# Key and query parts laid out in DRAM one copy per term, and read back in one plain 48-row DMA

## The diff under test

The key parts are stored to DRAM with one copy for each term, as the queries' are, in a layout of their own for each half n and head group h (`k_terms[n, h]` is 48 rows of 8 KB without gaps; `q_terms[h]` 48 rows of 4 KB). Each store now takes 64 rows of `parts`, one for each h. The low part also goes through DRAM. One plain DMA of 48 rows for each n and h then loads all six terms, where three DMAs did. The number of key stores goes from 4 to 12, of query stores from 3 to 6, of loads into `kr` from 12 to 4. The store of the high part of half 1 moves from ScalarE's queue to SyncE's, behind the query loads; a load of a half waits for all its stores.

```diff
--- before.py
+++ after.py
@@ -172,8 +172,8 @@
             return ctx.enter_context(nc.semaphore(name))
 
 
-        k_parts = nc.dram_tensor("k_parts", (NP - 1, 2, 2 * DK, PAIRS * S // 2), bf16, kind="Internal").ap()
-        q_terms = nc.dram_tensor("q_terms", (TERMS, 128, SQ), bf16, kind="Internal").ap()
+        k_terms = nc.dram_tensor("k_terms", (2, 2, TERMS, HALF, S // 2), bf16, kind="Internal").ap()
+        q_terms = nc.dram_tensor("q_terms", (2, TERMS, HALF, SQ), bf16, kind="Internal").ap()
 
         consts = sb("consts", [128, NCONST], fp32)
         strip_eye = sb("strip_eye", [128, 128], bf16)
@@ -263,11 +263,11 @@
         q_first_ready = sem("q_first_ready")
         part_ready = [sem(f"part_ready{p}") for p in range(NP)]
         rest_ready = sem("rest_ready")
-        k_stored = [[sem(f"k_stored{p}_{n}") for n in range(2)] for p in range(NP - 1)]
+        k_stored = [sem(f"k_stored{n}") for n in range(2)]
+        k_low_stored = [sem(f"k_low_stored{n}") for n in range(2)]
         q_stored = [sem(f"q_stored{p}") for p in range(NP)]
         q_loaded = sem("q_loaded")
         k_loaded = [sem(f"k_loaded{n}") for n in range(2)]
-        k_low_loaded = [sem(f"k_low_loaded{n}") for n in range(2)]
         bank_ready = sem("bank_ready")
         bank_free = sem("bank_free")
         max_joined = sem("max_joined")
@@ -315,30 +315,26 @@
 
         def store_queries(eng, p):
             eng.wait_ge(part_ready[p], 1)
-            dst = q_terms[Q_TERMS[p]].rearrange("i a t -> a i t")
-            eng.dma_start(dst, parts[:, p, 0:SQ].unsqueeze(1).broadcast_to(list(dst.shape))).then_inc(q_stored[p], 16)
-
-        def store_keys(eng, p, n):
+            for h in range(2):
+                dst = q_terms[h, Q_TERMS[p]].rearrange("i a t -> a i t")
+                eng.dma_start(dst, parts[HALF * h:HALF * (h + 1), p, 0:SQ].unsqueeze(1).broadcast_to(list(dst.shape))
+                              ).then_inc(q_stored[p], 16)
+
+        def store_keys(eng, p, n, stored_keys):
 
             eng.wait_ge(part_ready[p], n + 2)
-            eng.dma_start(k_parts[p, n].rearrange("e (a t) -> (e a) t", a=PAIRS), parts[:, p, CUTS[n + 1]]
-                          ).then_inc(k_stored[p][n], 16)
-
-        def load_keys(eng, p, n):
-
-            eng.wait_ge(k_stored[p][n], 16)
-            terms = K_TERMS[p].stop - K_TERMS[p].start
             for h in range(2):
-                src = k_parts[p, n, DK * h:DK * (h + 1), :]
-                eng.dma_start(kr[term_rows(h, K_TERMS[p]), n, :, :].rearrange("p a t -> p (a t)"),
-                              src.unsqueeze(0).broadcast_to([terms] + list(src.shape))).then_inc(k_loaded[n], 16)
-
-        def load_low_keys(eng, n):
-
-            eng.wait_ge(part_ready[NP - 1], n + 2)
+                dst = k_terms[n, h, K_TERMS[p]].rearrange("i a t -> a i t")
+                eng.dma_start(dst, parts[HALF * h:HALF * (h + 1), p, CUTS[n + 1]].unsqueeze(1).broadcast_to(list(dst.shape))
+                              ).then_inc(stored_keys[n], 16)
+
+        def load_keys(eng, n):
+
+            eng.wait_ge(k_stored[n], 2 * (NP - 1) * 16)
+            eng.wait_ge(k_low_stored[n], 2 * 16)
             for h in range(2):
-                eng.dma_start(kr[term_rows(h, K_TERMS[NP - 1]), n, :, :].rearrange("p a t -> p (a t)"),
-                              parts[HALF * h:HALF * (h + 1), NP - 1, CUTS[n + 1]]).then_inc(k_low_loaded[n], 16)
+                eng.dma_start(kr[term_rows(h, slice(0, TERMS)), n, :, :].rearrange("p a t -> p (a t)"),
+                              k_terms[n, h].rearrange("i (d a) t -> (i d) (a t)", d=DK)).then_inc(k_loaded[n], 16)
 
         def tile_keys(pair, t, tiles=1):
             first = t % (KT // 2) * 128
@@ -364,21 +360,20 @@
 
 
             store_queries(sp, 0)
-            store_keys(sp, 0, 0)
+            store_keys(sp, 0, 0, k_stored)
             store_queries(sp, 1)
-            store_keys(sp, 1, 0)
+            store_keys(sp, 1, 0, k_stored)
             store_queries(sp, 2)
-            sp.wait_ge(rows_set, 1)
-            load_keys(sp, 0, 0)
             for p in range(NP):
-                sp.wait_ge(q_stored[p], 16)
+                sp.wait_ge(q_stored[p], 32)
             sp.wait_ge(qz_zero, 1)
             for h in range(2):
                 sp.dma_start(qz[term_rows(h, slice(0, TERMS)), h, :, :].rearrange("p a t -> p (a t)"),
-                             q_terms.rearrange("i (h d a) t -> h i d (a t)", h=2, d=DK)[h]).then_inc(q_loaded, 16)
-            load_keys(sp, 1, 0)
-            load_keys(sp, 0, 1)
-            load_keys(sp, 1, 1)
+                             q_terms[h].rearrange("i (d a) t -> (i d) (a t)", d=DK)).then_inc(q_loaded, 16)
+            store_keys(sp, 0, 1, k_stored)
+            sp.wait_ge(rows_set, 1)
+            load_keys(sp, 0)
+            load_keys(sp, 1)
 
             sp.wait_ge(y_done, QT)
             sp.dma_start(out.rearrange("(t p) d -> p t d", p=128), y[:]).then_inc(stored, 16)
@@ -446,9 +441,9 @@
             take_low(0)
             take_low(1)
             take_rest(2)
-            load_low_keys(pool, 0)
+            store_keys(pool, 2, 0, k_low_stored)
             take_low(2)
-            load_low_keys(pool, 1)
+            store_keys(pool, 2, 1, k_low_stored)
 
             pool.wait_ge(f_loaded, 64)
             pool.wait_ge(factors_ready, 3)
@@ -515,9 +510,8 @@
             cut_part(1, 1)
             take_qk(2)
             cut_part(0, 2)
-            store_keys(act, 0, 1)
             cut_part(1, 2)
-            store_keys(act, 1, 1)
+            store_keys(act, 1, 1, k_stored)
             act.wait_ge(vr_set, 2)
             take_v(0)
             take_v(1)
@@ -742,8 +736,7 @@
 
             def wait_rows(n):
 
-                pe.wait_ge(k_loaded[n], 32 * 2)
-                pe.wait_ge(k_low_loaded[n], 32)
+                pe.wait_ge(k_loaded[n], 32)
                 pe.wait_ge(q_loaded, 32)
 
             def max_scores(g, i):
```

## The computation

```python
xn = layernorm(x)                                  # x: (2, 1024, 128)
Q, K, V = heads(xn @ WQ), heads(xn @ WK), heads(xn @ WV)     # 16 heads, d_k = 8
score = einsum('bhqd,bhkd->bhqk', Q, K) / sqrt(8) + causal_mask
p = softmax(score, axis=-1)
attn = einsum('bhqk,bhkd->bhqd', p, V).reshape(B, S, E) @ WO
ffn = fp8_gemm(xn.astype(bf16), kernel, input_scale, kernel_scale).astype(bf16) + bias
out = x + attn + ffn
```

## Where the time went without the edit

| | before |
|---|---|
| device time, 3 runs | 89.37 us median (89.37 to 89.63) |
| span of the profiled execution, slowest core | 87.0 us (cores 83.9 to 87.0) |
| busy: PE / DVE / ACT / POOL | 58.4 / 40.2 / 35.0 / 31.9 us |
| chain that ended last, by engine | DMA 38%, PE 34%, ACT 10%, POOL 5% |
| of it by line | DMA kr<-k_parts 20%, DMA k_parts<-parts 11% |
| bytes moved by DMA | 4.33 MB, mean 50 GB/s |
| HBM | read 2.89 MB, written 1.05 MB |

### Its profile

How to read it: one execution, slowest core, us unless ns; L and a number is a source line. 1 busy time by engine, 2 the same in 40 slices (tenths; PEclk the granted TensorE clock), 3 DMA queues, 4 the chain that set the end, 5 groups by cost and what they waited for, 6 DMA issues and landing times.

```text
span 87.0 us, 2211 instructions; the slowest of 8 cores (83.9 to 87.0 us)
## 1 busy us (share of the span) xinstructions
PE 58.4 (67%) x774; PEld 30.4 (35%) x774; DVE 40.2 (46%) x122; ACT 35.0 (40%) x53; POOL 31.9 (37%) x50
## 2 busy tenths in 40 slices
PE   2990588899994000038600499999999999899360
PEld 1320244344783000022100144354555565565140
DVE  2673956448763000009600068497698767003220
ACT  0331198582005000005130031475867589898120
POOL 5930733489770037779878720000000003000000
PEclk9999975999999995555555555599999999999965
DMA  0681500444453211111111000000000000000001
GB/s 0 182 194 47 121 0 1 138 134 104 132 132 114 83 77 79 79 56 60 53 53 45 4 0 0 8 0 0 8 0 0 8 0 8 4 8 0 0 0 60
DMA packets 4778, 4.33 MB, mean 50 GB/s; under 512 B 992, under 2 KB 4448, under 8 KB 4608
## 3 DMA queue, kind: packets, MB, share of 16 engines
q1 hardware_dynamic: 3184, 3.02, 11.1%
q10 hardware_dynamic: 1392, 0.92, 4.0%
q0 software_dynamic: 192, 0.26, 1.1%
HBM read 2.89 MB, written 1.05 MB: 45 GB/s over the span
## 4 chain that ended last, share of the span: by engine, by line
DMA 38%; PE 34%; ACT 10%; POOL 5%; issue 5%; DVE 4%; SPq 1%; ACTq 0%; DVEq 0%; POOLq 0%
DMA kr<-k_parts 20%; PE ps L839 11%; DMA k_parts<-parts 11%; PE ps L771 9%; DMA xs<-xk 8%; PE ps L820 6%; POOL rest L437 4%; PE ps L775 4%; ACT probs L535 3%; ACT parts L496 3%; ACT L508 1%; DVE xn L306 1%; POOL parts L441 1%; PE ps L798 1%; PE ps L882 1%
## 5 line engine op out<-in xcount | busy, mean ns | idle before, releaser
L620 DVE TENSOR_REDUCE half_max<-ps 128x1 f32<-128x512 f32 (+2 forms) x40 | 22.0, 580 | 27.1 <-PE ps L771 14.0
L771 PE MATMUL ps<-kr,qz 128*32 128x512 bf16 (+3 forms) x144 | 12.7, 409 | 18.0 <-DMA kr<-k_parts 17.6
L535 ACT ACTIVATE probs<-ps 128x1024 f32<-128x1024 f32 (+1 forms) x20 | 18.2, 938 | 15.9 <-PE ps L826 15.7
L839 PE MATMUL ps<-probs,vr 128*32 128x256 f32 (+7 forms) x256 | 12.0, 301 | 0.0
L771 PEld LDWEIGHTS ps<-kr,qz 128*32 128x32 bf16 x144 | 3.7, 102 | 21.5 <-issue 20.5
L546 ACT ACTIVATE qz<-ps 3x512 bf16<-3x512 f32 x7 | 4.1, 588 | 12.6 <-PE ps L787 12.5
L765 PE MATMUL ps<-qk,q_first 128*128 128x512 f32 (+3 forms) x24 | 8.7, 498 | 0.7 <-DVE q_first L601 0.7
L461 POOL TENSOR_TENSOR dense_bias<-dense,bias_sb 128x256 bf16<-128x256 bf16 x1 | 0.7, 669 | 22.2 <-DVE dense L666 22.2
L820 PE MATMUL ps<-qz,kr 64*128 64x256 bf16 (+7 forms) x128 | 8.2, 238 | 0.4 <-ACT probs L535 0.2
L693 PE MATMUL ps<-idle 128*128 128x512 bf16 x14 | 4.8, 518 | 1.6 <-DVE idle L556 1.6
L775 PE MATMUL ps<-mask,strip_eye 128*128 128x128 bf16 x32 | 5.7, 242 | 0.0
(11 more groups left out here) (79 smaller groups left out, 76.7 us busy)
## 6 DMA issues: line engine op xcount, KB each, us to landing
kr<-k_parts SPq DMA_DIRECT2D x4, 192.0 KB
kr<-k_parts SPq DMA_DIRECT2D x4, 128.0 KB
qz<-q_terms SPq DMA_DIRECT2D x2, 192.0 KB
xs<-xk ACTq DMA_DIRECT2D x1, 256.0 KB, 4.2
xs<-xk SPq DMA_DIRECT2D x1, 256.0 KB, 6.6
k_parts<-parts SPq DMA_DIRECT2D x2, 128.0 KB, 1.9
k_parts<-parts ACTq DMA_DIRECT2D x2, 128.0 KB, 5.8
kr<-parts POOLq DMA_DIRECT2D x4, 64.0 KB, 5.1
```

The costliest lines, as they stand in the source:

```text
L535: act.activation(probs[:, n % P_RING, :].rearrange("p (b c) -> p b c", b=2)[:, :, 0:used], ps_scores[:, n % S_RING, :, 0:used], ACT.Exp, s ...
L620: last = dve.tensor_reduce(flat[:, at:at + 1], bank[:, col:col + 128 * tiles], AX.X, ALU.max, negate=True)
L771: last = pe.matmul(bank[STRIP * n:STRIP * (n + 1), col:col + tiles * 128], qz[:, h, pair, STRIP * s:STRIP * (s + 1)], tile_keys(pair, firs ...
L839: last = pe.matmul(ps_out[32 * j:32 * j + 32, STRIP * t:SQ], vr[:, t, VC * (J * g + j):VC * (J * g + j) + VW], probs[:, n % P_RING, at:at ...
```

## Measured

Change in run time: -10.5%.

The changed kernel takes 79.91 us (median of 4 runs, 79.64 to 81.23) against 89.37 us (4 runs, 88.14 to 89.63); the ratio is 0.8949, 95% interval 0.8849 to 0.905. Some executions of any of these kernels are slower with a lower granted clock on the cores of one die, and the ratios compare the others where a kernel has enough of them. The prediction said 74.5 us, range 71.0 to 78.5: the direction was right, the gain of 9.5 us was forecast as 15.

A forecast was written before the change was run, and what follows sets the result against it. Key rows' arrival in SBUF was taken as the bound, its loads short of engines. From 89.4 us, 14 us for the second half's earlier start and 1 us for the clock gave 74.4 us; predicted 74.5 us, range 71.0 to 78.5 us.

The forecast's parts named there:

- The main cause of the gain: Key loads into SBUF: held to three, then two DMA engines at 77 and 49 GB/s; 48 rows give three for each of 16.
- the rate of all engines together: Stores and loads from 14.5 us: 3.8 MB at 200 to 300 GB/s takes 13 to 19 us, plus two or three of latencies.
- forecast for 35 us: TensorE's first-half work ends near 35 us, 14 us before the 48.98 us at which the second half started before.
- the clock: TensorE's clock up to 60 us: less time at 1.2 GHz gives back about 1 us more.
- Which arrival counts: Key halves in SBUF: first near 31 us, second near 34 us, within TensorE's 3 to 4 us of first-half work.

## Afterwards

### Why the prediction was right in direction and wrong in size

**The main cause of the gain was named and is shown.** The prediction said that the key loads before were short of DMA engines, since three or two copies stood outermost in their patterns, and that a plain load of 48 rows would use all sixteen. While the loads ran, the DMA share went from 0.12 to 0.19 at 49 to 77 GB/s before to 1.01 at 175 GB/s after. With the plain load laid out as 2 x 24 rows, all else equal, the share was 0.13 at 53 GB/s and the kernel took 100.5 us, against 79.9 us with 48 rows. So the spread is worth 20 us in the new order of transfers. Without it the new order of stores and loads, with 1 MB more to store, was 12 us slower than the kernel before (88.5 us beside it). The Trainium skill, "DMA: Bandwidth & Descriptors", section "Why a DMA increments its semaphore by 16 and not by 1", states that a DMA uses the largest number of engines up to 16 that divides the slowest dimension of both patterns. By that, 3 and 24 give three engines, 2 and 16 or 2 and 48 give two, 48 and 48 give sixteen, and the traces agree with their shares of 0.19, 0.12 and 0.13, and 1.01.

**The step that failed is the rate of all engines together.** The prediction let 3.8 MB flow at 200 to 300 GB/s without a gap from the first store near 14.5 us on, scaling the 20 GB/s that one engine had given, and so had half 0 of the keys in SBUF near 31 us and half 1 near 34 us. Measured, the first matmul on half 0 came at 34.3 us in the median over the cores and at 37.2 us on the slowest. Both halves of that step were off. From 14.5 us to the first key load, which went out at 25.3 us (median), the traffic was only 143 to 177 GB/s at a share of 0.65 to 0.78: the engines were not full, and SyncE's issues, 14 DMAs of 0.4 to 0.6 us each before the first key load, for which the forecast had no term, were 9% of the chain where they had been 1%. From the load's issue to the first matmul it then took 8.9 us (median). For a short time, at 26 to 28 us, with stores and loads both in flight, seven of the eight cores moved 270 to 321 GB/s and the eighth 202; with the key loads alone in flight, from 30 us on, it was 152 to 205 GB/s at shares of 0.82 to 1.07: with sixteen engines in use one engine gave about 11 GB/s where two had given 26 GB/s each. TensorE then started half 1 at 41.5 us, forecast for 35 us. These 6.5 us, less 0.4 us for the clock (1.4 us behind that point, forecast 1) and 0.6 us by which the device time gained more than the profiled span, make up the 5.4 us of the miss, to within 0.1 us.

**Part of that is the 64-row transfer.** Every store and load of the change touches rows of one half of the partitions. With both key loads of a half merged into one of 96 rows, the traffic per full share of the engines, with loads alone in flight, rose from a median of 175 to 256 GB/s, and the time fell to 78.0 us. With the stores made of 128 rows and the loads left at 48, it was the stores that rose, from a median of 228 to 318 GB/s, while the loads stayed at 167. With both the time fell to 76.9 us (ratio 0.8609, 0.847 to 0.8747, against 0.8949 for the change): 3 of the 5.4 us that were missing. (In all three the rows land in the wrong places: they price the transfers and are no kernels to use.) In the time the stores' rate and the halved number of store issues go together: two stores of 64 rows held SyncE for 1.2 to 1.3 us and one of 128 rows for 0.38 us, and the first key load went out at 23.2 us rather than 25.3 us. The runs do not separate what each is worth. The Trainium skill, "SBUF — State Buffer", section "Door 1: The DMA port swizzle", states that rows 0 to 63 reach only eight of the sixteen ports, worth about 218 GB/s. The traces agree for the loads, with 152 to 214 GB/s per full share for 48 rows and 213 to 301 for 96 rows; the 64-row stores lie a little above it with a median of 228, while stores of both head groups were in flight together. That the ports are the mechanism is the page's account, which fits here but was not isolated.

**Not the bytes queued ahead.** With half 0's loads issued ahead of 640 KB of half-1 stores, half 0 came only 0.5 us sooner after its issue (8.4 us for 8.9) and half 1 became late: 81.4 us, slower. The order of the change was the better one. In that run half 1's loads, the same 768 KB with nothing beside them, still took 7.0 us to the first matmul. So, by an estimate from the two halves of one run, some 1.4 us came from the bytes that moved beside half 0's loads, and most of the wait from the loads themselves.

**What the forecast left out.** The end is that of the slowest core. The cores ended between 83.9 and 87.0 us before and between 73.0 and 78.1 us after; the medians moved by 10.5 us, the slowest by 8.9. Which arrival counts was forecast rightly: half 1 was to be there by the time that TensorE had done its 3 to 4 us of work on half 0. On six of eight cores it was, 4.27 us after the first matmul, and on the other two TensorE waited 0.3 to 0.4 us more, so half 0's arrival sets the end.

**What stays open.** Even with little else in flight, 768 KB of key rows took 5.8 to 7.1 us from issue to landing, in one DMA of 96 rows (5.8 and 7.1) or two of 48 (6.5 from the second issue). In the variant of 76.9 us the second key half came behind such a load and a late store of its low part, and began at 37.5 us (median; 38.8 on the slowest core), where 35 us had been forecast. No run tells whether the length of these loads is the latency, the eight cores loading at once or the rows of 8 KB.

### What to carry to other kernels

Read the DMA share before pricing a transfer: a share of 0.12 to 0.19 at 25 GB/s for one engine says that the transfer is held to two or three engines, here by its pattern's outermost dimension, and that is worth even a threefold rise in stored bytes to remove. But don't multiply the rate of one engine by sixteen: here the total was 152 to 205 GB/s while the loads ran alone, so size the landing from a stretch in which all engines are busy with transfers of the same row range. Give the issues a term of their own, too: here fourteen of them came one after another on one queue before the first key load. And keep stores and loads at full partition height where the layout allows it; splitting them by head group cost rate and tripled the time of a store on the issuing queue (1.2 to 1.3 us for 0.38).

### What the runs showed of the hardware that was not expected

- A DMA on few engines moves far more for each of them (26 GB/s with two) than one on all sixteen (about 11 GB/s, with loads of 48 rows): 1.01 / 0.13 = 7.8 times the share gave 175 / 53 = 3.3 times the traffic.
- Issuing a store of 64 rows took SyncE 0.60 us (median), one of 128 rows 0.38 to 0.42 us, with the same number of copies.
- Stores of 64 rows moved 228 GB/s per full share and stores of 128 rows 318; loads of 48 rows 175 and loads of 96 rows 256 (medians). Changing the rows of one direction left the other's rate where it was (loads 175 and 167, with stores of 64 and of 128 rows).
- A 128 KB store issued from GpSimd took 8.32 us to land while the other queues kept the engines at shares of up to 1.15; the 64 KB stores from GpSimd in the changed kernel took 2.0 to 4.4 us.
- The granted clock differed between the cores of one run from the first matmuls on (0.50 or 1.00 at 14 to 18 us), and cores at the lower level issued their first key load up to 5 us later.
